# Forty matmuls on a constant block ahead of the first transposes

### What is the reference?

```python
def fake_quant(x, scale, zp):
    s, z = scale.reshape(()), zp.reshape(())
    return (jnp.clip(jnp.round(x / s + z), 0.0, 255.0) - z) * s

def xattn(x1, x2, s1, z1, s2, z2):
    return jnp.matmul(fake_quant(x1, s1, z1), fake_quant(x2, s2, z2))

def ffn(x, route_w, A, Bw):              # 8 experts of rank 16, scaling 1
    logits = jnp.einsum('bsd,ed->bse', x, route_w)
    topk_v, topk_idx = jax.lax.top_k(logits, 1)
    route_weight = jax.nn.one_hot(topk_idx[..., 0], 8) * topk_v
    h = jnp.einsum('bsd,erd->bser', x, A)
    return jnp.einsum('bser,eor->bso', route_weight[..., None] * h, Bw)

x = x + xattn(layernorm(x), ctx, ...)    # ctx is 2 x 1024 x 1024
x = x + ffn(layernorm(x), route_w, A, Bw)
```

### What was edited?

VectorE writes a 128x512 bf16 block of ones before it waits for its first input. TensorE waits for that, and runs forty matmuls of the block with its own first 128 columns into a bank that the kernel doesn't use until the products of tile 1, which begin with `start=True`. Then the old program follows.

```diff
+    WARM = 40
...
+        warm = sb("warm", [P, H], BF16)
...
+        warm_set = sem("warm_set")
...
+            nc.vector.memset(warm[:, :], 1.0).then_inc(warm_set, 1)
             dve.wait_ge(given_landed, 16)
             nc.vector.reciprocal(r_s1, g_s1)
...
+            pe.wait_ge(warm_set, 1)
+            for _ in range(WARM):
+                nc.tensor.matmul(p_s3[:, 1, :], warm[:, 0:P], warm[:, :], start=True, stop=True)
             pe.wait_ge(const_ready, 4)
             transpose_a1(0, 0)
             pe.wait_ge(a1T_ready, 16)
```

### Where does the old version spend its time?

One profiled execution on the slowest core, in us unless ns is written; L12 is line 12 of the kernel. 1 busy time (PEld: TensorE's weight loads), 2 busy tenths in 40 slices (PEclk: granted clock), 3 DMA queues, 4 the chain that ended last, 5 costly groups with the idle time before them and its releaser, 6 DMA issues.

```text
span 92.4 us, 1445 instructions
## 1 busy us (share of the span) xinstructions
PE 69.1 (75%) x404; PEld 47.0 (51%) x410; DVE 73.0 (79%) x241; ACT 46.4 (50%) x78; POOL 30.3 (33%) x62
## 2 busy tenths in 40 slices
PE   0000048899799938999399899999999999999450
PEld 0000031534275906945395568569567766989130
DVE  0087999997599999999999998969845875695970
ACT  4001959412987647689404891983686009550100
POOL 6000569378056995497623006004100000000000
PEclk9999999999999999999999999999999999999999
DMA  1999999999999999000920083046009500005065
GB/s 53 158 361 415 420 419 408 411 413 403 415 403 410 404 413 390 39 0 2 255 94 4 0 223 124 0 93 252 0 2 310 216 39 0 7 0 222 5 234 220
DMA packets 9577, 19.03 MB, mean 206 GB/s; under 512 B 4832, under 2 KB 4832, under 8 KB 9568
## 3 DMA queue, kind: packets, MB, share of 16 engines
q1 hardware_dynamic: 9424, 18.91, 55.9%
q10 hardware_dynamic: 144, 0.00, 0.1%
HBM read 13.67 MB, written 4.19 MB: 193 GB/s over the span
## 4 chain that ended last, share of the span: by engine, by line
PE 43%; DVE 41%; DMA 5%; issue 5%; ACT 1%; SPq 0%; DVEq 0%; ACTq 0%
PE p_main L615 16%; PE p_s L645 10%; PE p_t L638 6%; DVE stats L406 5%; DMA x_all<-in_x_dram 5%; DVE x_all L523 5%; DVE q L440 4%; DVE ctx_r L433 3%; DVE lh L509 3%; DVE wh L514 3%; PE p_s L658 3%; PE p_s L659 2%; PE p_s L660 2%; DVE x L486 2%; DVE lh L504 2%
## 5 line engine op out<-in xcount | busy, mean ns | idle before, releaser
L615 PE MATMUL p_main<-q,a1T 128*128 128x512 bf16 (+1 forms) x106 | 27.9, 399 | 2.4 <-ACT a1T L296 1.2
L243 POOL TENSOR_SCALAR ctx_rp<-ctx_f,fixed,given 128x1024 int16<-128x1024 f32 x12 | 14.9, 1247 | 10.6 <-DMA ctx_f<-in_ctx_dram 10.0
L615 PEld LDWEIGHTS p_main<-q,a1T 128*128 128x128 bf16 x112 | 11.0, 101 | 13.4 <-issue 1.7
L284 ACT ACTIVATE q_u<-x_all,shift,scale 128x1024 uint8<-128x1024 f32 (+1 forms) x8 | 9.9, 1240 | 11.0 <-POOL shift L235 7.7
L645 PEld LDWEIGHTS p_s<-wT,x2T 128*128 128x128 f32 x112 | 13.8, 190 | 1.1 <-DVE whT_lo L518 0.3
L645 PE MATMUL p_s<-wT,x2T 128*128 128x136 f32 x112 | 14.2, 281 | 0.0
L611 PE MATMUL p_t<-ident_b,a 128*128 128x128 bf16 x32 | 3.3, 264 | 12.5 <-ACT a L291 12.5
L301 ACT COPY x2T<-p_t 128x512 f32<-128x512 f32 (+1 forms) x16 | 9.1, 587 | 6.2 <-PE p_t L638 6.2
L486 DVE SCALAR_TENSOR_TENSOR x<-p_main,fixed,x_all 128x512 f32<-128x512 f32 x14 | 10.4, 748 | 1.4 <-PE p_main L615 1.3
L406 DVE BATCH_NORM_STATS2 stats<-x_all 128x6 f32<-128x512 f32 x16 | 10.7, 682 | 0.2 <-DMA x_all<-in_x_dram 0.2
L523 DVE SCALAR_TENSOR_TENSOR x_all<-p_s,ln,x 128x512 f32<-128x512 f32 x14 | 9.9, 741 | 1.1 <-PE p_s L660 1.1
(11 more groups left out here) (88 smaller groups left out, 103.4 us busy)
## 6 DMA issues: line engine op xcount, KB each, us to landing
ctx_f<-in_ctx_dram SPq DMA_DIRECT2D x8, 1024.0 KB, 11.9
x_all<-in_x_dram SPq DMA_DIRECT2D x7, 512.0 KB, 10.2
out_dram<-x_all SPq DMA_DIRECT2D x6, 512.0 KB, 2.9
out_dram<-x_all SPq DMA_DIRECT2D x4, 256.0 KB, 2.0
wT<-in_down_dram SPq DMA_DIRECT2D x1, 544.0 KB, 13.3
x_all<-in_x_dram SPq DMA_DIRECT2D x2, 256.0 KB, 4.1
bT<-in_up_dram SPq DMA_DIRECT2D x1, 512.0 KB, 14.0
a1T<-a SPq DMA_TRANSPOSE x4, 3.1
```

Of the source, the lines that this page charges most:

```text
L243: nc.gpsimd.tensor_scalar(ctx_rp[:, n % 4, :], ctx_f[:, b, k, :], r_s2, g_z2, ALU.mult, ALU.add).then_inc(pool_rounded, 1)
L284: nc.scalar.activation(q1_u8[:, bass.ds(p, 1), :], x_all[:, bass.ds(t, 1), :], ACT.Identity, scale=scale1[:, bass.ds(t, 1)], bias=shift1[: ...
L615: return nc.tensor.matmul(out[:, h, :], a1T[:, p, k, :], q2[:, bass.ds(b * K + k, 1), H * h:H * h + H].rearrange("p a n -> p (a n)"), star ...
```

### How fast was the old version?

| | us |
|---|---|
| time, median of 3 runs | 94.15 (94.13 to 94.18) |
| span of the profiled execution | 92.4 |
| TensorE matmuls busy | 69.1 (75%) |
| VectorE busy | 73.0 (79%) |
| ScalarE busy | 46.4 (50%) |
| GpSimd busy | 30.3 (33%) |

### What happened to the run time?

Slower: a run takes 1.4% more time than it did.

| | before | after |
|---|---|---|
| time, median of 4 runs each, same chip (us) | 94.14 (94.11 to 94.18) | 95.56 (95.20 to 95.70) |
| span of the profiled execution (us) | 92.4 | 93.6 |

The change makes the kernel slower: ratio 1.014, 95% interval 1.0116 to 1.0165. The forecast was 94.15 us with a range of 93.9 to 94.6.

The account below looks back on a forecast made before the run. The prediction took VectorE's rounding and clipping of the context, not TensorE, to bound the stage up to 24.04 us. With minus 0 and plus 0 on the path, it forecast 94.15 us, range 93.9 to 94.6.

Parts of the forecast that it names:

- minus 0, plus 0: On the path: TensorE's savings become waiting before 24.04 us, the memset falls in VectorE's idle time; net nothing, 94.15 us.
- worst case: From 24.04 to 27.5 us TensorE runs at half pace, some 2 us lost: 96.1 us; slower by over 0.2%: chance 0.16.
- longer wait ahead of 24 us: Before 24.04 us: TensorE's savings, up to 4 us on matmuls and about 1 us on transposes, become waiting.
- TensorE was not what bound the kernel ahead of 24 us: Up to 24.04 us the chain runs through VectorE's rounding and clipping of the context; TensorE idles 0.68 us before it.
- 11 were estimated: Ahead of the first transposes: about ten matmuls at 0.43 us and thirty at 0.22, 11 us, ending near 12 us.
- hidden as foreseen: Even if the forty matmuls end 1.5 us late, the shorter TensorE work behind them hides it.
- The fear of a falling clock: A longer TensorE wait before 24.04 us, some 3 us, lets the clock fall; the stretch to 27.5 us then slows.
- one wait of 1.73 us: At 34.91 us TensorE's matmuls were fast after 1.73 us idle; a longer idle time was not in the rows.
- some 24 matmuls behind the forty: Between the forty and 24.04 us: these run at the fast pace and save up to 4 us, all becoming waiting.

### Why was the prediction wrong?

**The measured cause.** The change costs 1.42 us (94.14 to 95.56) because it moves TensorE's program, not because of what the forty matmuls do. Their 80 instructions push the landing of a jump, over a block of correction matmuls that these inputs don't need, from instruction 419 of the compiled program to 499. There TensorE stands still for 1.27 us ahead of the last matmul of tile 2's first product, on the path that sets the end. The last matmul starts 1.20 us later than before. Two runs isolate it. The kernel before with 80 more instructions that are jumped over and never run, and no added work at all, took 95.36 us and had a gap of 1.49 us at that matmul. The forty full matmuls written as a loop, 13 instructions longer than the kernel before, took 94.26 us, the same as before (ratio 0.9997, 0.9982 to 1.0012), and had no gap.

**Why the place matters.** The program comes in transfers of 16 KB, 256 instructions. In the change one of them ran from 28.1 to 29.2 us, and TensorE stood still from 29.4 to 30.6. The end of the gap follows the end of that transfer. Four kernels have the gap: the change, the same with forty or with thirty-two matmuls of only 16 columns, and the one with 80 instructions that never run. Their gaps measured 1.27, 1.13, 1.27 and 1.49 us, the transfer ended at 29.2, 29.1, 29.1 and 29.8 us, and each time TensorE resumed 1.43 to 1.46 us after that end. In the kernel before the same transfer ran from 28.4 to 29.5 us, but the jump landed at 419; TensorE came to the instructions from 432 on only from about 30 us on, in a straight run, with no gap. With a hundred narrow matmuls, 200 more instructions at the head, the transfer started at 8.5 us, and the gap was gone although the program was longer. The Trainium skill, "Runtime: NRT & Kernel Launch", section "Instruction fetch mechanics", says that programs are fetched in 16 KiB blocks of 256 instructions in order, and that a taken branch to a place outside the blocks at hand waits for the fetch; the five transfers of 16 KB and the gap at the jump agree. The transfer had begun 1.3 us before the gap, so it wasn't started by this jump. No record says which instructions TensorE holds at a moment; that it waited for the missing block is inferred from these times and not read from a trace.

**The step that failed.** The prediction's sum was "minus 0, plus 0": it counted what the added instructions do, and gave their mere presence in TensorE's program no price. That term measured 1.27 us on the path in the trace, and 1.42 us in the time. Its worst case, 96.1 us by a clock that falls behind 24.04 us, had the right side and a wrong reason: the granted clock was back at full speed by then, and no longer wait ahead of 24 us came.

**What was right.** TensorE was not what bound the kernel ahead of 24 us: in the change it still waited 0.32 us for VectorE and started on the seventh block of the context at 24.07 instead of 24.04. The forty took 11.67 us where 11 were estimated, and ended at 13.0 instead of 12, which was hidden as foreseen. But the faster pace did not turn into a longer wait ahead of 24 us, as the prediction had it. The wait there shrank from 0.68 to 0.32 us: the first transposes started 1.2 us later than before, and the shorter work behind them only partly made up for it.

**What was half right.** The fear of a falling clock. It did fall, near 17.5 us, behind two waits of 1.16 and 1.37 us, as windows of the kernel after show (length, busy time of each engine, granted clock, DMA share, GB/s):

```profile
16.00:18.00 2.00, 0.86 (x9) 0.67 (x10) 1.97 (x4) 1.13 (x3) 0.35 (x1) 0.88 1.03 411
18.00:20.00 2.00, 2.00 (x6) 0.69 (x5) 1.97 (x5) 0.96 (x1) 1.06 (x1) 0.50 1.03 411
20.00:22.00 2.00, 2.00 (x8) 0.78 (x7) 1.49 (x8) 0.20 (x1) 1.92 (x3) 0.77 1.02 408
```

The granted clock is 0.50, the level of 1.2 GHz, in the middle one. It was back before 24 us, where it would have cost, and the forty written as a loop, with the same fall, lost nothing. The prediction leaned on one wait of 1.73 us that was followed by fast matmuls, and counted some 24 matmuls behind the forty as fast. The forty bought the fast pace only until about 17.5 us.

**What stays open.** Up to which instruction the jump can land without a gap: a landing at instruction 432 (the loop) was free, one at 483 (thirty-two narrow matmuls) was not. I had put that edge within 13 instructions of 512, and that was wrong. Why TensorE resumed 1.4 us after the transfer's end wasn't tried; the DMA engines were at a share of 1.02 then. Nor was it tried why the transfer came at 28.0 to 28.7 us in seven kernels, whether their programs were 48 instructions shorter or 80 longer. In all seven it started 3.1 to 3.5 us after TensorE had begun the last block of the context for tiles 0 and 1 (24.8 to 25.3 us), where it jumps over four correction blocks within 1 us. That the first block of the program ended within that stretch in each, and the transfer followed from that, would fit; it isn't shown. With the change's forty matmuls and the correction blocks of tiles 0 and 1 shortened, two runs took 94.15 and 94.42 us and two 95.77 and 95.83, and what delayed the latter pair isn't known. In the profiled run 1.20 us of the 1.42 are seen.

### What carries over to other kernels?

Instructions are not free even where their engine waits: in a program with branches they move the landings, and here a landing that moved by 64 to 80 instructions cost 1.1 to 1.5 us on the path, most likely because its block of the program hadn't come. Before adding unrolled work ahead of such code, look in the page for "instruction" transfers and in the timeline for "issue" gaps at branches, and try the addition as a loop. Warming TensorE is worth something only where TensorE's own pace ends the stage; look first at who releases it there.

### What did the runs show of the hardware?

- Eighty instructions of TensorE's program that were never executed cost 1.1% (94.19 to 95.36 us).
- In four kernels with a gap of 1.13 to 1.49 us at a jump, TensorE resumed 1.43 to 1.46 us after a 16 KB transfer of program had ended.
- A transfer of the program came at 28.1 us or, with 200 more instructions at the head, at 8.5 us. That run had no gap at the jump, but VectorE's path was about 1.4 us late by 25.45 us, and the kernel took 95.18 us.
- The granted clock fell to 0.50 some 4.5 us after forty matmuls in a row, with two waits of 1.16 and 1.37 us between.
- The same forty 128x512 matmuls ahead of everything took 11.67 us in the change, and 10.12 and 10.15 us as a loop and with shortened correction blocks.
- The clock line of the kernel before reads full speed from the start, yet its first transposes took 1.01 us and those at the fast pace 0.61. There the durations told the pace, and not that line.
